# Feed forward: norm of z and its gamma and beta one turn earlier, six banks at the opening; second batch's layernorm in single operations with its root on GpSimd

**Profiler page.** One profiled execution on the slowest core, in us unless ns is written; L12 is line 12 of the kernel. 1 busy time (PEld: TensorE's weight loads), 2 busy tenths in 40 slices (PEclk: granted clock), 3 DMA queues, 4 the chain that ended last, 5 costly groups with the idle time before them and its releaser, 6 DMA issues. The chain is left out here.

```text
span 2859.2 us, 83224 instructions
## 1 busy us (share of the span) xinstructions
PE 2716.0 (95%) x34176; PEld 1732.0 (61%) x34176; DVE 2352.7 (82%) x4157; ACT 2448.4 (86%) x4759; POOL 2292.6 (80%) x2001
## 2 busy tenths in 40 slices
PE   5899999999999999999999999999999999788986
PEld 2466666665666566656666666666666666556664
DVE  4688888998999898768888889999999988567764
ACT  3799999998999899889999999999999999645543
POOL 3799989988898889789999899999999999323433
PEclk8999999999999999999999999999999999899998
DMA  3322212111111112122222212222212112211210
GB/s 101 74 53 55 52 41 72 40 41 40 41 41 41 34 41 43 26 83 55 54 55 52 47 41 43 43 43 43 43 40 42 41 39 88 84 45 63 71 52 23
DMA packets 207101, 144.90 MB, mean 51 GB/s; under 512 B 157824, under 2 KB 181632, under 8 KB 206720
## 3 DMA queue, kind: packets, MB, share of 16 engines
q1 hardware_dynamic: 206720, 139.58, 20.1%
HBM read 51.20 MB, written 37.88 MB: 31 GB/s over the span
## 5 line engine op out<-in xcount | busy, mean ns | idle before, releaser
L515 POOL TENSOR_TENSOR p_l<-p_f,p_h 128x512 f16<-128x512 f32 x1536 | 1943.8, 1294 | 114.8 <-ACT p_h L583 113.0
L636 DVE TENSOR_REDUCE mx<-ps_aux 128x1 f32<-128x512 f32 x2048 | 1351.3, 681 | 311.4 <-PE ps_aux L787 303.7
L582 ACT ACTIVATE p_f<-ps_score 128x512 f32<-128x512 f32 x2048 | 1274.6, 625 | 32.8 <-PE ps_score L816 32.8
L583 ACT ACTIVATE p_h<-ps_score 128x512 f16<-128x512 f32 x2048 | 1283.7, 629 | 0.0
L841 PEld LDWEIGHTS ps_ctx<-v_hi_one_lo,p_h 128*128 128x128 f16 x16384 | 892.4, 97 | 246.0 <-issue 2.0
L841 PE MATMUL ps_ctx<-v_hi_one_lo,p_h 128*128 128x65 f16 (+1 forms) x16384 | 922.1, 194 | 2.0 <-issue 1.0
L841 PE MATMUL ps_ctx<-v_hi_one_lo,p_l 128*128 128x65 f16 x8192 | 792.1, 192 | 0.0
L815 PE MATMUL ps_score<-q_hilo,k_hihi 128*128 128x512 f16 x2048 | 779.2, 380 | 9.3 <-ACT v_new L544 5.4
L816 PE MATMUL ps_score<-q_hi_max,k_lo_one 65*128 65x512 f16 x2048 | 780.7, 381 | 0.0
L787 PE MATMUL ps_aux<-k_hihi,q_hilo 128*128 128x512 f16 x2048 | 621.3, 382 | 30.8 <-DVE mx L636 22.9
L654 DVE TENSOR_TENSOR p_l<-p_f,p_h 128x512 f16<-128x512 f32 x512 | 538.2, 1051 | 22.5 <-ACT p_h L583 22.5
(11 more groups left out here) (169 smaller groups left out, 2204.5 us busy)
## 6 DMA issues: line engine op xcount, KB each, us to landing
v_heads<-v_new SPq DMA_DIRECT2D x64, 258.0 KB, 2.1
v_hi_one_lo<-v_heads SPq DMA_DIRECT2D x32, 516.0 KB, 6.1
heads<-ctx_n SPq DMA_DIRECT2D x128, 128.0 KB, 2.0
x_all<-heads SPq DMA_DIRECT2D x8, 2048.0 KB, 8.8
k_hihi<-hi_st SPq DMA_DIRECT2D x62, 256.0 KB, 4.4
q_hi_max<-hi_st SPq DMA_DIRECT2D x32, 256.0 KB, 3.5
k_lo_one<-lo_st SPq DMA_DIRECT2D x32, 256.0 KB, 4.3
q_hilo<-hi_st SPq DMA_DIRECT2D x31, 256.0 KB, 3.2
```

The costliest lines, as they stand in the source:

```text
L515: nc.gpsimd.tensor_tensor(p_l[:, r], p_f[:, r], p_h[:, r], ALU.subtract).then_inc(lo_pool, 1)
L582: nc.scalar.activation(p_f[:, r], ps_score[:, bank], ACT.Exp, scale=exp_scale)
L583: nc.scalar.activation(p_h[:, r], ps_score[:, bank], ACT.Exp, scale=exp_scale).then_inc(exp_done, 1)
L636: nc.vector.reduce_max(mx[:, blk % 2, tt, ch:ch + 1], ps_aux[:, n % SIDE], AX_X).then_inc(max_read, 1)
```

**Starting point.**

| | us |
|---|---|
| median of 3 executions (lowest, highest) | 2858.32 (2857.1, 2859.85) |
| profiled execution, its time | 2860.95 |
| profiled execution, its span | 2859.2 |
| busy in the span: TensorE, VectorE, ScalarE, GpSimd | 2716.0, 2352.7, 2448.4, 2292.6 |
| feed forward: opening 2455 to 2518.5, TensorE busy in it | 63.5, 44.12 |
| one steady turn, 2605.6 to 2650, TensorE and VectorE busy in it | 44.4, 40.33 and 33.29 |
| turn 6, 2785.4 to 2826, TensorE busy in it | 40.6, 26.22 |
| turn 7 and end, 2826 to 2859, TensorE busy in it | 33.0, 23.62 |

**Reference program.**

```python
a = attn(layernorm(x))            # softmax(q k / 8) v, joined heads
z = layernorm_x + a @ Wo + bo     # y in the source
z = (z - mean) * rsqrt(var + 1e-3) * gamma + beta
x1 = x + layernorm(z)
n = layernorm(x1)
o = (silu(n @ (wg/127).T) * (n @ (wu/127).T)) @ (wd/127).T
out = x1 + layernorm(o)
```

**Modification.** In attention the statistics of the second batch are made one tile at a time, one operation every 8 steps from head 6 on; the first guess of the root stays on VectorE, its 15 operations of refinement go to GpSimd, one every 4 steps; the scaling follows from head 11 on. In the feed forward the norm of z of group g+2 with its whole root (VectorE) and its gamma and beta is made at the end of turn g; the later steps of the chain of g+1 move forward in the turn. The opening uses six PSUM banks for both first groups, splits the first weight behind four tiles, and calls Silu once early. The wait for the last context stores moves to the load that reads them. GpSimd's addition of bo comes in two halves.

Attention, the attention's end, the load, and the wait of z's norm:

```diff
+def pool_piece(nc, n, small, move):
+
+    _, mv, v, y, w = small
+    if n == 0:
+        return nc.gpsimd.tensor_scalar(v[:, :], v[:, :], -0.5, None, ALU.mult)
+    if n == POOL_ROOT - 2:
+        return nc.gpsimd.tensor_tensor(w[:, :], mv[:, :, 0], y[:, :], ALU.mult)
+    if n == POOL_ROOT - 1:
+        return nc.gpsimd.tensor_scalar(move[:, :], w[:, :], -1.0, None, ALU.mult)
+    if n % 4 == 1:
+        return nc.gpsimd.tensor_tensor(w[:, :], y[:, :], y[:, :], ALU.mult)
+    if n % 4 == 2:
+        return nc.gpsimd.tensor_tensor(w[:, :], w[:, :], v[:, :], ALU.mult)
+    if n % 4 == 3:
+        return nc.gpsimd.tensor_scalar(w[:, :], w[:, :], 1.5, None, ALU.add)
+    return nc.gpsimd.tensor_tensor(y[:, :], w[:, :], y[:, :], ALU.mult)
...
-    def norm_part_at(g, t):
-
-        pair, rest = divmod(g - 6, 4)
-        part = {(0, 10): 0, (0, 28): 1, (1, 10): 2, (1, 28): 3}.get((rest, t))
-        return (pair, part) if 0 <= pair < NB // 2 and part is not None else None
+    def norm_work_at(g, t):
+
+        place, rest = divmod((g - 6) * STEPS + t - 6, NORM_STEPS)
+        return place if g >= 6 and rest == 0 and place < NORM_PLACES else None
+
+    def root_piece_at(g, t):
+
+        piece, rest = divmod((g - 10) * STEPS + t - 1, 4)
+        return piece if g >= 10 and rest == 0 and piece < POOL_ROOT else None
 
     def scale_tile_at(g, t):
 
-        pair, rest = divmod(g - 6, 4)
-        if 0 <= pair < NB // 2 and rest == 2 and t % 4 == 2 and t < 4 * 2 * TB:
-            return 2 * pair + t // 4 // TB, t // 4 % TB
-        return None
+        place, rest = divmod((g - 11) * STEPS + t - 2, NORM_STEPS)
+        return divmod(place, TB) if g >= 11 and rest == 0 and place < KT else None
...
+            def root_piece(n):
+
+                cols = slice(KT, 2 * KT)
+                if n == 0:
+                    pool.wait_ge(seed_step, 2)
+                else:
+                    pool.wait_ge(root_step, n)
+                pool_piece(nc, n, (stats_b, mv_b, var_b, roots[:, cols], square_b), shifts[:, cols]).then_inc(root_step, 1)
...
+            def norm_work(place):
+
+                v, y = var_b[:, :], roots[:, KT:2 * KT]
+                if place < KT:
+                    gr, t = divmod(place, TB)
+                    dve.wait_ge(x_in[gr], 32)
+                    nc.vector.bn_stats(stats_b[:, place], x_all[:, gr, t]).then_inc(tiles_seen, 1)
+                elif place < KT + KT // 2:
+                    dve.wait_ge(tiles_seen, KT)
+                    for n in range(2 * (place - KT), 2 * (place - KT) + 2):
+                        ins = nc.vector.bn_aggr(mv_b[:, n], stats_b[:, n])
+                    ins.then_inc(moments_ready, 1)
+                elif place == KT + KT // 2:
+                    dve.wait_ge(moments_ready, KT // 2)
+                    nc.vector.tensor_scalar(v, mv_b[:, :, 1], EPS_LN, None, ALU.add).then_inc(seed_step, 1)
+                else:
+                    dve.wait_ge(seed_step, 1)
+                    nc.vector.tensor_scalar(y.bitcast(I32), v.bitcast(I32), -0.5, RSQRT_SEED, ALU.mult, ALU.add)\
+                        .then_inc(seed_step, 1)
...
-            for u in range(2):
-                sp.wait_ge(ctx_out[u], (HEADS * NB // 2 + 1) * 16)
...
+                if g >= G // B:
+                    for u in range(2):
+                        sp.wait_ge(ctx_out[u], (BLOCKS // 2 + 1) * 16)
...
-                if g == 0:
-                    act.wait_ge(opening_root, SHIFT)
-                else:
-                    act.wait_ge(z_root, g * POOL_ROOT)
+                act.wait_ge(z_root, (g + 1) * SHIFT)
```

ScalarE in the feed forward:

```diff
             def start():
+                for k in range(4):
+                    hi_c(0, k, k, opening_bank(k))
                 prepare(0)
-                for k in range(CT):
-                    hi_c(0, k, k, ps_t[:, k % 2])
+                for k in range(4, CT):
+                    hi_c(0, k, k, opening_bank(k))
                 norm_x(0)
                 for k in range(1, 4):
                     prepare(k)
+                nc.scalar.activation(sg[:, 0, 0:1], ident[:, 0:1], ACT.Silu)
                 for k in range(4):
-                    hi_c(1, k, CT + k, second_bank(k))
+                    hi_c(1, k, CT + k, opening_bank(k))
+                norm_x(1)
                 norm_z(0)
                 for k in range(4, CT):
-                    hi_c(1, k, CT + k, second_bank(k))
-                norm_x(1)
+                    hi_c(1, k, CT + k, opening_bank(k))
                 norm_attended(0)
                 norm_residual(0)
                 high_normed(0, 2 * CT)
+                norm_z(1)
 
             def turn(g, u):
 
@@ -1169,18 +1220,18 @@
                             hi_c(g + 2, k, base(g) + k, ps_t[:, k % 2])
                     if f:
                         hi_h(f - 1)
-                    if f == 0 and chains(g):
-                        norm_z(g + 1)
-                    if f == 3 and feeds(g):
+                    if f == 1 and feeds(g):
                         norm_x(g + 2)
+                    if f == 3 and chains(g):
+                        norm_attended(g + 1)
                 hi_h(FT - 1)
-                if chains(g):
-                    norm_attended(g + 1)
                 if g:
                     norm_o(g - 1)
                 if chains(g):
                     norm_residual(g + 1)
                     high_normed(g + 1, base(g) + (CT if feeds(g) else 0))
+                if feeds(g):
+                    norm_z(g + 2)
```

GpSimd in the feed forward:

```diff
-                nc.gpsimd.tensor_tensor(xn[:, :, :], xn[:, :, :], wide(bo_r, TB), ALU.add).then_inc(xn_ready, 1)
-
-            def root_z(g):
-
-                pool.wait_ge(z_moments, (g + 1) * MOMENTS)
-                pool_root(nc, pool, small_z, shift_z, z_root, (g - 1) * POOL_ROOT)
+                for h in range(2):
+                    add_half(g, h)
+
+            def add_half(g, h):
+
+                tiles = slice(2 * h, 2 * h + 2)
+                pool.wait_ge(xn_scaled, g + 1)
+                nc.gpsimd.tensor_tensor(xn[:, tiles], xn[:, tiles], wide(bo_r, 2), ALU.add).then_inc(xn_ready, 1)
...
-                    if f == 3 and feeds(g):
-                        add_bo(g + 2)
-                if feeds(g):
-                    root_z(g + 2)
+                    if f in (3, 4) and feeds(g):
+                        add_half(g + 2, f - 3)
```

VectorE in the feed forward:

```diff
             def start():
+                for k in range(4):
+                    lo_c(0, k, opening_bank(k))
                 prepare(0)
-                for k in range(CT):
-                    lo_c(0, k, ps_t[:, k % 2])
+                for k in range(4, CT):
+                    lo_c(0, k, opening_bank(k))
                 for k in range(1, 4):
                     prepare(k)
                 add_x(0)
                 moments_z(0)
-                root_here(small_z, shift_z, opening_root, 0)
+                root_z(0)
                 for k in range(3):
-                    lo_c(1, k, second_bank(k))
+                    lo_c(1, k, opening_bank(k))
                 dve.wait_ge(const_loaded, 48)
                 gamma_beta(0)
                 moments_chain(0, 1, z[0])
                 root_chain(0, 1)
                 for k in range(3, CT):
-                    lo_c(1, k, second_bank(k))
+                    lo_c(1, k, opening_bank(k))
                 first_residual(0)
                 moments_chain(0, 2, x1[0])
                 root_chain(0, 2)
                 add_x(1)
                 low_normed(0)
                 moments_z(1)
+                root_z(1)
+                gamma_beta(1)
 
             def turn(g, u):
-                if g:
-                    moments_o(g - 1)
                 for f in range(FT):
                     dve.wait_ge(u_full, g * FT + f + 1)
                     dve.wait_ge(silu_done, g * FT + f + 3)
@@ -1354,14 +1410,15 @@
                     if feeds(g):
                         for k in feed_at(f):
                             lo_c(g + 2, k, ps_t[:, k % 2])
+                    if f == 0 and g:
+                        moments_o(g - 1)
                     if f == 1 and chains(g):
-                        gamma_beta(g + 1)
+                        moments_chain(g + 1, 1, z[1 - u])
                     if f == 2 and chains(g):
-                        moments_chain(g + 1, 1, z[1 - u])
+                        root_chain(g + 1, 1)
                     if f == 4 and chains(g):
-                        root_chain(g + 1, 1)
+                        first_residual(g + 1)
                 if chains(g):
-                    first_residual(g + 1)
                     moments_chain(g + 1, 2, x1[(g + 1) % 3])
                     root_chain(g + 1, 2)
                 if g:
@@ -1369,8 +1426,11 @@
                 if feeds(g):
                     add_x(g + 2)
                     moments_z(g + 2)
+                    root_z(g + 2)
                 if chains(g):
                     low_normed(g + 1)
+                if feeds(g):
```

(78 more changed lines are left out.)

**Estimate beforehand.** TensorE sets attention's pace, losing mainly to VectorE; most of its feed-forward waits end on VectorE. Gains 7 + 20 + 3 + 6 + 7 = 43 us gave 2815 us, set to 2818 for partial overlap, range 2802 to 2838 us.

**Outcome.**

| | before | changed |
|---|---|---|
| median, us (executions) | 2859.09 (4) | 2808.93 (4) |
| lowest and highest, us | 2857.1, 2860.53 | 2808.73, 2810.7 |
| profiled execution: time, span | 2860.95, 2859.2 | 2810.7, 2808.9 |

What follows compares the result with a forecast made beforehand.

Steps and rivals of the forecast that it cites:

- Attention, forecast 7 us: Second batch's norm in attention: TensorE waits 10.1 us for row maxima; replacing four bursts per block pair returns about 7 us.
- single operations between maxima: Attention: norm work as single operations instead of bursts; with the root on GpSimd, to give back about 7 us.
- the root on GpSimd: Attention: second batch's root made by GpSimd; with single operations between maxima, to give back about 7 us.
- Steady turns, forecast 4 us each and 20 us in all: Feed forward, turns 1 to 5: VectorE reaches its last cT sooner; 4 us from each turn, 20 us.
- Opening, forecast 7 us: Feed forward's opening: six banks replace two, weight split not first, 2 us context store wait off the start; 7 us.
- Turn 0, forecast 3 us: Feed forward, turn 0: 3 us gained, against 4 us from each of turns 1 to 5.
- turn 6, forecast 6 us: Feed forward, last group's chain: with z ready beforehand, turn 6 gets back 6 of its 14.0 us.
- The way to a slower kernel: Turn ends: z's root, gamma, beta hold VectorE, about 4 us late in seven turns; GpSimd delays attention's low parts; 2885 us.

**Why the prediction was right, and where its sum was not.**

The prediction was 2818 us with a range of 2802 to 2838; measured were 2808.93 us, so the direction and the range held, and the gain was 50 us where it had 40. The main cause of the gain is that VectorE, which TensorE waited for in both stages, no longer carries small operations of an inverse square root at times when it has no slack and GpSimd works beside it. In attention that is the root of the second batch: put back as one burst of ten operations it cost 6.1 us, and the kernel before has two such bursts. In the feed forward it is the root of the chain of norms, which ran beside GpSimd's long addition of bo: with the turns put back as before the kernel took 2836.13 us, and with that addition then cut to one column (bo left out of z but for it) 2815.7 us, 20.4 us less.

- **Attention, forecast 7 us, measured 15.3 us: the term that was mis-sized.** The forecast read "about 7 us" from TensorE's 10.1 us of waits on row maxima. The waits did fall, by 7.8 us. But behind the two root bursts TensorE's granted clock stood at 0.50, from 658.2 to 665.0 us and again from 955.1 to 958.5 us, and matmuls at half clock count as busy, not as waiting. Ten microseconds at half clock are, as an estimate, 5 us of lost work. With attention alone put back as before the kernel took 2824.25 us, 15.3 us more; the traces put the attention's part at 16.5 us between the kernels before and after, and at 13.4 us for this run. About 3 us of it stand neither in these waits nor in the clock, and stay open. The prediction also took "single operations between maxima" and "the root on GpSimd" for one step. They are two: with the root in single operations but left on VectorE the kernel took 2814.09 us, nearly the 2815.01 us of the root in one burst. Nine of its ten operations, 0.17 us alone, took 0.82 us each there, 7.4 us against 3.4 us of idle time. Moving the root to GpSimd is what paid; the spreading paid nothing measurable without it. In the burst only three operations were stretched, to 1.1 us each, before GpSimd ran out of work; spread out, all nine met a busy GpSimd.
- **Steady turns, forecast 4 us each and 20 us in all, measured 18.8 us.** The size was right, and the loop was rightly said to be held by VectorE before its last cT (the transposed attention output). The prediction gave the gain to four moves together: gamma, beta and z's scaling out of the loop, o's statistics behind the first product, the addition of bo in halves, the root two slices earlier. It named the root stretched beside the addition. The collision alone is large enough for the whole gain: with the old turns and the addition of bo cut to one column a turn took 40.7 us, where the old turn takes 44.4 and the changed one 41.1. The halved addition was not needed: with it whole and all else changed, the kernel took 2810.16 us. Gamma and beta left the loop, but o's statistics, 2.2 us of VectorE, now stand behind its first product; what each of these moves did was not tried alone.
- **A part of each turn's gain is clock.** TensorE waited 3.7 us within the projection in the old turn, and the projection's last 75 matmuls then took 9.82 us; the changed kernel waits 0.9 us there and they take 8.36 us, 1.5 us less for the same matmuls. This row of the kernel before is of the first 2.5 us of the 75 (length, busy us and instructions of PE, PEld, DVE, ACT, POOL, granted clock 0.50, DMA share, GB/s):

```profile
2631.50:2634.00 2.50, 2.50 (x13) 1.75 (x14) 1.23 (x1) 2.50 (x6) 0.48 (x1) 0.50 0.02 7
```

- **Opening, forecast 7 us, measured 6.0 us** (5.2 before the first projection and 0.8 behind it, by the traces). The first transpose of the feed forward starts 1.26 us after the last context operation where it was 3.08 us. Between its 32 transposes TensorE waited 4.3 us for cT to leave the two banks (2.91, 0.71 and 0.71 us), and with six banks it does not wait there at all. The weight split that now stands later holds the first projection for 2.0 us instead. The parts were not tried alone.
- **Turn 0, forecast 3 us, measured 6.0 us; turn 6, forecast 6 us, measured 3.8 us.** In turn 0 the cause is again the turn itself and not the opening or the early Silu: with the old turns behind the new opening this stretch took 55.2 us, where it takes 55.7 before and 49.7 in the changed kernel, and with the one-column addition 51.1 us. So 4.1 of the 6.0 us are the collision with the addition of bo. Turn 6 has neither transposes nor a projection to hide its chain: it still waits 10.3 us for the last norm, though z was ready, and the end took 0.8 us more. The two misses nearly cancel, which is luck.
- **The way to a slower kernel did not come.** It had z's root, gamma and beta hold VectorE past the next products, 4 us in each of seven turns (28 us, which makes 2886 us and not the 2885 us that it gave). In the changed turn VectorE ends gamma and beta at 2615.76 us, and its next product starts at 2617.53 us after waiting 1.76 us for TensorE. The root of z cost 1.9 us of a stretch in which VectorE had been idle 5.08 us.

The Trainium skill, page "SBUF — State Buffer", section "Who interferes with whom", says that a VectorE instruction with two SBUF inputs contends with a GpSimd instruction that reads SBUF, that one with at most one SBUF input outside the two-port modes does not, and that the port pair they share is an exclusive lock. The traces agree: 0.16 us became 2.28 us beside an addition of 2.36 us and ended with it, the residual took 2.05 us beside GpSimd where it took 1.23 us in the kernel before, and the product with one input in PSUM kept its 0.74 us. The section also says that issue order decides who blocks, so that GpSimd can lose too. That is seen as well: the whole addition took 3.33 us when it met the residual's addition and 2.36 us in the turns of before.

Two SBUF inputs are not needed for the stretch. The first guess of the root has one, and in the turn before it took 1.09 us beside a low part of GpSimd, where in the changed turn it takes 0.17 us. No run here shows whether this operation is in a two-port mode.

```profile
2620.52 1.09 DVE L98 TENSOR_SCALAR norm_chain_root<-norm_chain_var 128x4 int32<-128x4 int32 x1
```

**What to carry to other kernels.**

Price a small VectorE operation with its inputs in SBUF by what GpSimd is doing beside it, not by its own 0.16 us; look in the timeline for tiny operations with durations near those of GpSimd's, and move the one or the other. Where VectorE has too little idle time left, as here (3.4 us against 7.4), spreading its operations out gains nothing, and giving them to an engine for which TensorE does not wait does. Add to a wait of TensorE what the matmuls behind it lose at the lower clock: the waits view leaves it out, the windows show it.

**What the runs showed of the hardware that was not expected.**

- In attention and in the steady turns of before, each wait of TensorE of 3.3 to 3.8 us was followed by a granted clock of 0.50 (1.2 GHz): the last 75 matmuls of a projection took 9.82 us behind it and 8.36 us without. The length of the wait does not settle it alone. In turn 0 of the kernel before a wait of 2.40 us, after one of 1.29 us shortly ahead, was followed by 0.50 (2528.7 to 2532 us), and in the opening of the kernel with the turns put back a wait of 3.16 us was followed by 1.00 (2448 to 2453 us). With ten root operations spread on VectorE, where no wait was over 1.1 us, the clock of every stretch of 10 us was 1.00.
- Operations on 4 columns and on 16 columns of VectorE took the same time beside GpSimd: 1.05 to 1.13 us in the feed forward, 1.08 to 1.11 us in attention, near GpSimd's 1.16 us for one low part. Between these two widths no difference shows.
